# Reordering the head of a two-layer graph network kernel: loads, dummy products, transposes and masks

## The edit

The four x tiles are no longer loaded ahead of W_lin: two are, and the other two follow it; the bias row is loaded ahead of W_left. The dummy products at the start go from 9 to 21, and there are 2 and 3 of them behind the first two transposes where there were 1 and 0. The transposes of x tiles 2 and 3 are issued inside linear products 1 and 2, behind six of their nine matmuls. VectorE and ScalarE take the first steps in another order, GpSimd takes the powers of tiles 2 and 3 one by one, and makes the masks of the second group in turn 1, not in the head.

```diff
--- before.py
+++ after.py
@@ -25,7 +25,7 @@
     INV_TEMPER = 1.0 / float(H) ** 0.5
     DDOF = (H / (H - 1.0)) ** 0.5
     EPS_LN, EPS_IN, EPS_SUM = 1e-3, 1e-5, 1e-10
-    WARM = 9
+    WARM = 21
     HI, LO = 0, 1
 
     PASSES = ((HI, HI), (HI, LO), (LO, HI))
@@ -229,12 +229,14 @@
                 sp.dma_start(adj_in[:, g], adj_g[g]).then_inc(adj_loaded[g], 16)
 
 
-            for b in range(GROUP):
+            for b in range(2):
                 load_x0(b)
             for c in range(CH):
                 sp.dma_start(w_raw[:, 0, c], W_lin_turned[0][c * 128:(c + 1) * 128, :]).then_inc(lin0_loaded[c], 16)
+            for b in range(2, GROUP):
+                load_x0(b)
+            sp.dma_start(bias_row[:, 0], b_lin[0:1, :].to_broadcast([128, H])).then_inc(bias_loaded, 16)
             load_raw(1)
-            sp.dma_start(bias_row[:, 0], b_lin[0:1, :].to_broadcast([128, H])).then_inc(bias_loaded, 16)
             load_raw(2)
             sp.dma_start(x_in[1][:, :, :], x_g[1]).then_inc(x1_loaded, 16)
             load_adj(0)
@@ -321,7 +323,7 @@
                         i += 1
                 mm.then_inc(project_mm, 1)
 
-            def linear(t, b):
+            def linear(t, b, turn_within=None):
                 layer, g = layer_of(t), group_of(t)
                 n = WEIGHTS.index((layer, LIN))
 
@@ -351,6 +353,8 @@
                                   start=(half == HI), stop=False)
                 i = 0
                 for hs, ws in WEIGHTS_LAST if t == 0 else PASSES:
+                    if i == 2 * CH and turn_within is not None:
+                        x_turn(*turn_within)
                     if t == 0 and ws == HI:
                         wait_hT(t, hs, b)
                     if b == 0 and n != 0 and (hs, ws) != (LO, HI):
@@ -424,13 +428,12 @@
 
             warm(WARM)
             x_turn(0, 0)
-            warm(1)
+            warm(2)
             x_turn(0, 1)
+            warm(3)
             linear(0, 0)
-            x_turn(0, 2)
-            x_turn(0, 3)
-            linear(0, 1)
-            linear(0, 2)
+            linear(0, 1, turn_within=(0, 2))
+            linear(0, 2, turn_within=(0, 3))
             for k in range(BLOCKS):
                 project(0, k)
                 if k >= 3:
@@ -536,17 +539,18 @@
                 act.activation(z[group_of(t)][:, b, :], context_bank(t, b)[:, 0:H], ACT.Identity,
                                bias=c_shift[:, b:b + 1], scale=c_inv[:, b:b + 1]).then_inc(ctx_normed_act, 1)
 
+            x_turn(0, 0)
             first_linear_weight(0)
             first_linear_weight(1)
-            x_turn(0, 0)
+            x_turn(0, 1)
             first_linear_weight(2)
-            x_turn(0, 1)
+            act.wait_ge(const_ready, 4)
+            linear(0, 0)
             weight(1)
             x_turn(0, 2)
             x_turn(0, 3)
-            act.wait_ge(const_ready, 4)
-            for b in range(GROUP - 1):
-                linear(0, b)
+            linear(0, 1)
+            linear(0, 2)
             weight(2)
             for k in range(BLOCKS):
                 project(0, k)
@@ -626,7 +630,7 @@
                 dve.bn_aggr(x_mv[:, g, b, :], x_bn[:, g, b, :]).then_inc(x_moments, 1)
 
             def x_normalise(g, b):
-                dve.wait_ge(x_scale, (1, 2, 3, 3)[b] if g == 0 else 4)
+                dve.wait_ge(x_scale, b + 1 if g == 0 else GROUP + 1)
                 dve.tensor_scalar(z[g][:, b, :], x_in[g][:, b, :], x_mv[:, g, b, 0:1], x_rstd[:, g, b:b + 1],
                                   ALU.subtract, ALU.mult).then_inc(x_normed, 1)
 
@@ -765,24 +769,24 @@
             x_moment(0, 0)
             x_statistics(0, 1)
             x_moment(0, 1)
-            x_statistics(0, 2)
             x_normalise(0, 0)
-            x_statistics(0, 3)
-            x_moment(0, 2)
-            x_moment(0, 3)
             x_normalise(0, 1)
             first_linear_weight(0)
             x_turn(0, 0)
+            x_turn(0, 1)
             first_linear_weight(2)
-            x_turn(0, 1)
+            x_statistics(0, 2)
+            x_moment(0, 2)
+            x_statistics(0, 3)
+            x_moment(0, 3)
             x_normalise(0, 2)
-            x_normalise(0, 3)
-            weight(1)
-            x_turn(0, 2)
-            x_turn(0, 3)
             dve.wait_ge(bias_loaded, 16)
             linear_sum(0, 0)
+            x_normalise(0, 3)
             linear_sum(0, 1)
+            x_turn(0, 2)
+            weight(1)
+            x_turn(0, 3)
             linear_low(0, 0)
             linear_sum(0, 2)
             linear_low(0, 1)
@@ -990,14 +994,16 @@
             x_power(0, 0, 1, 1)
             x_power(0, 1, 2, 2)
             first_linear_weight(1)
-            x_power(0, 2, 4, 3)
+            x_power(0, 2, 3, 3)
+            x_power(0, 3, 4, 4)
             pool.wait_ge(const_ready, 4)
-            x_power(1, 0, GROUP, 4)
+            x_power(1, 0, GROUP, 5)
             masks(0)
-            masks(1)
             pool.wait_ge(vec_loaded, VECS)
             for t in range(LAST):
                 context_std(t, 0, GROUP)
+                if t == 0:
+                    masks(1)
             affine_scale(LAST - 1, 0, 2)
             affine_shift(LAST - 1, 0, 2, 1)
             linear_low(LAST, 0)
```

## The program it belongs to

```python
h = relu(layernorm(x, eps=1e-5))                       # x: 64 graphs x 128 nodes x 384
for l in range(2):
    m_left, m_right = h @ W_left[l].T, h @ W_right[l].T
    u_left, u_right = h @ m_left.T / sqrt(384), h @ m_right.T / sqrt(384)     # per graph
    u = u_left * triu(adj) + u_right * tril(adj, -1)    # adj symmetric
    e = exp(u) * adj
    attention = e / (sum(e, axis=2) + 1e-10)
    h = relu(layer_norm(attention @ (h @ W_lin[l].T + b_lin[l]), ln_a[l], ln_b[l]))   # ddof=1, eps 1e-3
return x + h
```

## The kernel as it stood

| what | value |
| --- | --- |
| time, median of 3 runs | 135.38 us (134.46 to 135.72) |
| span of the profiled execution, slowest core | 134.4 us (cores 131.5 to 134.4) |
| busy share of TensorE, VectorE, ScalarE, GpSimd | 87%, 76%, 39%, 22% |
| TensorE busy at 0-5, 5-10, 10-15, 15-20 us | 3.43, 2.38, 3.50, 5.00 us |
| granted TensorE clock in the same stretches | 1.00, 0.96, 0.50, 0.86 |
| issue of the load of the second group of x | 5.83 us |

### Its profile

The page is one execution under the profiler, slowest core; times in us unless marked ns, Lnnn a source line. Parts: engine busy times, 40 slices in busy tenths (PEclk is TensorE's granted clock), DMA queues, the critical chain, the costliest instruction groups (busy, mean ns, idle before and its releaser), DMA issues.

```text
span 134.4 us, 1838 instructions; the slowest of 8 cores (131.5 to 134.4 us)
## 1 busy us (share of the span) xinstructions
PE 117.2 (87%) x676; PEld 105.7 (79%) x676; DVE 101.9 (76%) x217; ACT 52.2 (39%) x95; POOL 29.6 (22%) x40
## 2 busy tenths in 40 slices
PE   5745999959999999999999999999999996997600
PEld 5634998837998888899988888999999995995200
DVE  0484779799678876958965696679749899869893
ACT  3043536322271712873532458445322441251300
POOL 5423000993000002000000200000002493247240
PEclk9995599999999999999999999999999999999655
DMA  4796993894000000000000000000000000600113
GB/s 118 153 268 127 309 290 59 233 351 167 0 0 2 0 5 0 0 2 0 0 5 0 0 0 0 0 5 0 0 0 0 7 0 0 234 0 0 57 47 130
DMA packets 8152, 8.63 MB, mean 64 GB/s; under 512 B 1232, under 2 KB 8144, under 8 KB 8144
## 3 DMA queue, kind: packets, MB, share of 16 engines
q1 hardware_dynamic: 8144, 8.52, 21.9%
HBM read 6.95 MB, written 1.57 MB: 63 GB/s over the span
## 4 chain that ended last, share of the span: by engine, by line
PE 70%; DVE 15%; DMA 6%; POOL 2%; SPq 2%; issue 2%; ACT 1%; DVEq 0%; POOLq 0%
PE bank L319 30%; PE bank L364 19%; PE bank L388 12%; PE bank L421 6%; DMA w_raw<-_L_gnn_W_lin_turned_dram 6%; DVE expT L691 2%; DVE z L630 2%; PE bank L288 2%; POOL x_rstd L950 2%; PE bank L271 2%; DVE expT L700 1%; DVE x_bn L622 1%; SPq L225 1%; DVE em_full L693 1%; DVE u_sum L684 1%
## 5 line engine op out<-in xcount | busy, mean ns | idle before, releaser
L319 PE MATMUL bank<-hT,w 128*128 128x512 f32 (+1 forms) x270 | 53.4, 351 | 2.7 <-DVE nT L651 2.6
L319 PEld LDWEIGHTS bank<-hT,w 128*128 128x128 f32 x270 | 43.6, 188 | 9.6 <-DVE nT L651 3.4
L364 PE MATMUL bank<-w,hT 128*128 128x384 f32 x144 | 30.1, 357 | 1.9 <-ACT w L495 1.5
L364 PEld LDWEIGHTS bank<-w,hT 128*128 128x128 f32 x144 | 26.2, 199 | 2.6 <-ACT w L495 2.0
L516 ACT ACTIVATE nT<-bank 128x512 fp32r<-128x512 f32 (+1 forms) x30 | 15.4, 512 | 32.2 <-PE bank L319 32.2
L651 DVE TENSOR_TENSOR nT<-bank,nT 128x512 fp32r<-128x512 f32 (+1 forms) x30 | 17.0, 577 | 9.1 <-ACT nT L516 9.0
L955 POOL TENSOR_TENSOR c_std<-c_mv,half_pow 128x4 f32<-128x4 f32 (+1 forms) x5 | 4.4, 887 | 75.3 <-DVE c_mv L715 75.3
L388 PE MATMUL bank<-nT,hT 128*128 128x256 f32 x144 | 18.5, 284 | 0.0
L388 PEld LDWEIGHTS bank<-nT,hT 128*128 128x128 f32 x144 | 18.0, 191 | 0.0
L421 PE MATMUL bank<-h_lin,expT 128*128 128x386 f32 (+1 forms) x48 | 11.2, 355 | 1.6 <-DVE expT L691 0.8
L421 PEld LDWEIGHTS bank<-h_lin,expT 128*128 128x128 f32 x48 | 8.5, 190 | 3.4 <-DVE expT L691 1.5
(11 more groups left out here) (58 smaller groups left out, 115.4 us busy)
## 6 DMA issues: line engine op xcount, KB each, us to landing
w_raw<-in_L_gnn_W_left_dram SPq DMA_DIRECT2D x2, 576.0 KB, 9.5
w_raw<-in_L_gnn_W_right_dram SPq DMA_DIRECT2D x2, 576.0 KB, 11.4
x_in<-in_x_dram SPq DMA_DIRECT2D x4, 192.0 KB, 4.0
x_in<-in_x_dram SPq DMA_DIRECT2D x1, 768.0 KB, 13.3
out_dram<-z SPq DMA_DIRECT2D x2, 384.0 KB, 2.4
out_dram<-z SPq DMA_DIRECT2D x4, 192.0 KB, 1.9
w_raw<-_L_gnn_W_lin_turned_dram SPq DMA_DIRECT2D x3, 192.0 KB, 5.7
w_raw<-_L_gnn_W_lin_turned_dram SPq DMA_DIRECT2D x1, 576.0 KB, 7.9
```

What stands on the lines that cost most here:

```text
L319: mm = pe.matmul(project_bank(k, first, end), w[ws][:, layer, m, o, c * 128:(c + 1) * 128], hT[g][hs][:, o, first * S:end * S], start=(i = ...
L364: mm = pe.matmul(linear_bank(t, b)[:, 0:H], hT[g][hs][:, c, b * S:(b + 1) * S], w[ws][:, layer, LIN, c, :], start=(i == 0 and not own_bias ...
```

## Forecast, written ahead of the run

The first 35 us were taken as bound by TensorE waiting for the third W_lin piece, then by half-speed linears. VectorE's chain (2.2 us) and masks (0.2 us), summed as 2.3, gave 135.4 - 2.3 = 133.1 us, range 131.3 to 135.1.

## Measured

The kernel now needs 3.2% more time.

| what | before | after |
| --- | --- | --- |
| time, median of 5 runs | 135.49 us (134.46 to 135.72) | 139.69 us (138.6 to 140.21) |
| ratio of the times, 95% interval | | 1.032 (1.027 to 1.038) |
| spans of the 8 cores, one profiled execution | 131.5 to 134.4 us | 134.5 to 136.8 us |
| TensorE busy | 117.2 us | 120.4 us (core 3 of the execution shown, span 136.6 us) |

What follows compares the result with a forecast made beforehand.

Steps and rivals of the forecast that it cites:

- the third W_lin piece: First limit in the head: TensorE waits for this piece, landing at 11.64 us; the new load order lands it before 9 us.
- The linears at half speed: Second limit in the head: TensorE runs the linear products at half speed, 373 against 187 ns each.
- The linears back to back: Head on TensorE: linears start at 10.5 us, 27 products and two transposes take 5.7 us, ending near 16.2 us, 3.3 us earlier.
- The dummies: Start of the head: 21 dummy products then delay TensorE, ending at 11.4 us, or near 8.5 us if later ones run faster.
- The x load as the floor: Group 1 of x lands near 19 us, not brought forward, so VectorE's chain moves only from 21.2 to about 19 us.
- The terms of the sum: Gains on VectorE: 2.2 us from its earlier chain and 0.2 us from the masks, given as 2.3 us in all.
- one sentence on the other side: Dummies run slowly to 11.4 us, the clock falls, a longer gap slows projection 4: 136.4 us; slower given 0.08.
- Off the path: Masks of group 1 in turn 1: their 2.8 us of GpSimd were claimed not to lie on the path.
- The 0.2 us: Masks of group 1 leaving the head stretch may give 0.2 us more on VectorE.

## Afterwards

### Why the prediction was wrong

The forecast was 2.3 us faster, and the kernel is 4.2 us slower (ratio 1.032).

**The main cause.** Two things add up. First, TensorE stands idle for 1.4 us at 16 us, since ScalarE splits W_left (1.15 us) ahead of rectifying tile 2, and for another 1.4 us at 30 us, since VectorE has not made the low half that projection 4 waits for; behind one of the two its clock falls to 1.2 GHz on some cores. In each of five executions at least three cores took 136.3 us or more and the fastest core 134.0 to 134.5 us, and the slowest core is the time. Ten dummy products put into these two idle stretches, and nothing else, kept the clock up on all cores and brought the time from 139.69 to 137.63 us: half of the loss goes with the lost clock. Second, VectorE starts on the second group of x later: at 21.1 to 21.4 us on the three cores of the change that kept their clock (spans 134.5 to 134.6 us), at 18.7 to 19.8 us on seven of the eight cores of the kernel before (131.5 to 132.9 us). Against the latest of those seven the head is 1.5 us later; another 0.6 us is lost in turn 1.

**The step that failed first: what bounded the head before.** The prediction let the third W_lin piece, landing at 11.64 us, stand for the kernel. That held on the one core that the page shows, the slowest of that execution. On six of the other seven cores the chain goes through the landing of W_left instead. Core 2 of the kernel before, chain of waits:

```profile
4.06 7.78 DMA w_raw<-in_L_gnn_W_left_dram
...
18.65 1.85 DVE x_bn L622 x4
```

On these six cores the third piece had landed at 9.2 to 9.6 us, so the new load order had nothing there to give back. One core's worst case was forecast away, while on most cores the next limit, W_left, was not moved forward.

**The linears at half speed.** The prediction's second limit was the lower clock of the linear products. The half speed is there on all eight cores of the kernel before: the matmuls of the first linear product are 0.32 us apart, against 0.175 us at full clock. But it bounds nothing on most of them. With only the dummies added to that kernel these matmuls ran 0.175 us apart on every core, and seven cores started the statistics of the second group at 18.4 to 19.7 us, where seven cores of the kernel before have 18.7 to 19.8 us.

**The linears back to back.** The prediction ran the 27 matmuls of three linear products from 10.5 to 16.2 us without a wait. They ended at 18.5 to 21.0 us on the eight cores, later than the 16.3 to 17.8 us of seven cores of the kernel before. The start was near: on the slowest core two matmuls at 11.01 us and the rest from 12.00 us, since the dummies ended at 9.48 us and the piece of W_lin that the third needs was split behind the rectifying of tile 1. What was not read at all is the order of the other engines: the statistics of tiles 2 and 3 come behind the splits on VectorE, so tile 2 is turned at 14.95 us, and its rectifying comes behind the W_left split. With that last order alone undone the kernel took 138.23 us, 1.5 us less. The diff showed both moves.

**The dummies.** They were named as what delays TensorE, and rightly: with 9 at the start instead of 21 the time was 138.49 us, 1.2 us less, and the cores that kept their clock took 132.1 to 133.2 us. The dummies alone, put into the kernel before, cost 0.6% (0.2 to 1.0%), 136.39 us. The 42 instructions ran to 8.0 us on the best core and 9.5 us on the slowest, at the lower end of the 8.5 to 11.4 us that was forecast. They did bring the full clock to the first linear products, where it was worth nothing, and did not keep it up where it mattered, as they end before the two idle stretches.

**The x load as the floor.** VectorE's chain was expected to move from 21.2 to 19 us, held by the load of the second group of x. In no core of the change did VectorE wait for that load: it landed at 15.7 to 19.4 us, and VectorE came to it at 21.1 to 23.2 us, late by its own chain. (The terms of the sum, 2.2 and 0.2 us, make 2.4 us and not 2.3; the result does not hang on it.)

**The clock.** The prediction had the mechanism in its one sentence on the other side: the clock falls and a longer gap slows projection 4. It priced this and the dummies at 136.4 us together. The gap did not even grow longer (1.39 us before and after). What was missed is that a low clock in the head of the kernel before costs little, and one here about 2 us on the core that has it. In the kernel before TensorE was at the lower clock from 9.6 to 12 us on all eight cores, while most chains waited for W_left. On six of them it was back at 12.1 to 14.4 us, with spans of 131.5 to 132.7 us; on the other two at 15.2 and 16.4 us, with 132.9 and 134.4 us. In the changed kernel it fell for a stretch between 17.3 and 21.4 us on three cores and between 30.3 and 33.9 us on two, where nothing absorbs it. The idle stretch alone does not decide it: the same 1.39 us ahead of projection 4 cost no core of the kernel before its clock, and three of eight once the dummies were added. Why it is one core and not another is open. The page "TensorE: Matmul & The Clock Gate" of the Trainium skill, Part 1, says that the reduced rate is the default and that activity releases it; the trace agrees, with 0.57 granted right behind the idle stretch and 1.00 once it is filled, and with the dummies at the start 0.21 us apart at first and 0.11 us later.

**The masks.** "Off the path" was wrong by 0.6 us: turn 1 is that much longer on all eight cores. The 0.2 us that their leaving the head was to give is there: from the start of projection 4 to that of projection 5 it takes 2.45 us on the cores whose clock is up, where five cores of the kernel before take 2.7 us. While GpSimd makes them in turn 1, two VectorE steps of four columns take 0.72 and 1.00 us instead of 0.15 and 0.16 us, and ScalarE's normalising and a transpose on TensorE wait for them (0.39 us idle). With the masks back in the head the kernel took 139.16 us, within the noise of that size, and the steps their old times. The page "SBUF — State Buffer" of the Trainium skill, "Who interferes with whom", says that a VectorE instruction with two SBUF inputs contends with a GpSimd instruction that reads SBUF, as an exclusive lock; the rows agree, and each of the two steps ends as a mask does.

**What adds up, and what stays open.** With the order on ScalarE, the 9 dummies and the masks all undone the kernel took 136.64 us (ratio 1.006, 1.001 to 1.010), so 3.1 of the 4.2 us. Averaged over the eight cores its spans are even those of the kernel before, 132.7 us, where the change has 135.7 us; what is left is that the cores lie further apart (the slowest at 134.65 us against 133.9 us, medians). In half of its cores W_left, landing at 15.1 to 15.4 us, is the chain, against 11.8 to 13.3 us in the kernel before. The bias row ahead of W_left makes it late: loaded behind it again, with no other edit, W_left landed at 11.6 to 12.8 us on all cores. But the row then landed at 12.3 to 14.7 us, VectorE waited 3.45 us for it on the slowest core, and the time rose to 137.65 us, since in the new order tile 2 waits behind both.

How the 4.2 us divide is only partly known. The span of the slowest core accounts for 2.9 us: 136.5 to 136.8 us in five executions, against 133.0 to 135.0 us, median 133.8 us, in 26 of the kernel before. The time is 1.7 to 1.8 us above that span in the kernel before and 2.0 to 3.5 us in the changed one, and no trace shows what takes the difference. The ten dummies in the idle stretches took about 1 us off each of the two parts, so the 2.1 us that they brought are shown, and the way from the clock to the time is shown for half of them.

### What to carry to other kernels

Before crediting the removal of a wait, read the same stretch on the other cores: the slowest core's wait can be an outlier, with another limit right behind it on the rest. When a head is reordered, follow one tile through every engine in its program order, because one long step ahead of a short one on a side engine (1.15 us ahead of 0.5 us here) stops TensorE. Dummy products paid here where TensorE would be idle and not at the start: ten in the two gaps brought 2.1 us, and twelve more at the start cost 1.2 us.

### What the runs showed of the hardware

- The clock fell behind idle stretches of TensorE of only 1.4 us, on some cores and not on others of one execution: at 17 to 18 us on cores 1, 2 and 3, at 30 us on cores 0 and 5, and not at all on cores 4, 6 and 7. Behind the stretch at 30 us nine products of 512 columns took 3.9 us on the cores that lost it and 2.37 us on core 2. Filling those stretches with 128-column products kept the clock at 1.00 on all eight.
- The dummies at the start, back to back, took 6.5 to 7.9 us for 42 instructions in the cores of one execution. On the slowest they started 0.21 us apart until 7.7 us and 0.11 us apart from then on, though the profile prints a granted clock of 1.00 for both. The trace has no record of the clock before 4.8 to 7.8 us on the eight cores, and on three cores of the kernel before none before 13.7 to 14.4 us, where matmuls were 0.32 us apart and then 0.175 us: a 1.00 printed ahead of the first record does not show the clock that TensorE had.
- Two VectorE steps of 0.15 us grew to 0.72 and 1.00 us beside a GpSimd product of two SBUF tiles.
